# Two sections of a gated matrix product, from the third pair of tiles on as seven block products in place of eight

## The chip, the cores and the metric

The kernel runs on one core of one Trainium2 chip. The metric is device time in microseconds (us): before the change the median of three runs is 464.86 us (463.56 to 466.47). The trace comes from one profiled execution of 464.70 us, of which 461.9 us lie between its first and last instruction.

## The reference, cut to what matters

The input `x` holds 64 sequences of 32 rows by 512 features. For each sequence two low-rank adapters are picked by an index, and the rows go through a gated block with a residual, and after it through a small mix of the 32 rows that is also picked by an index:

```
gate = x @ W_gate.T + 0.5 * (x @ A_gate[i].T) @ B_gate[i].T      # 512 -> 1376
up   = x @ W_up.T   + 0.5 * (x @ A_up[i].T)   @ B_up[i].T        # 512 -> 1376
act  = silu(gate) * up
h    = x + act @ W_down.T + 0.5 * (act @ A_down[i].T) @ B_down[i].T   # 1376 -> 512
out  = h + einsum('bct,bcd->bdt', h, weights[c])
```

All of it is float32. The kernel keeps that accuracy by splitting every operand into a high part, which TensorE multiplies at its fast rate, and a low part that holds the rest; each product is three: high by high, high by low, low by high.

## The kernel before, in words

Four sequences make a tile of 128 rows, and two tiles (t = 0 and 1) make a pair; there are eight pairs. The 1376 columns of gate and up are cut into three sections of 352, 512 and 512 columns (s = 0, 1, 2). A pair therefore has six units, in the order (s, t) = (0,0), (0,1), (1,0), (1,1), (2,0), (2,1). The first half of the kernel, called gate/up here, runs over the eight pairs; pair 0 is written out by hand, because the weights land and are split during it. The second half runs over the 16 tiles with W_down.

A unit is `base` (L888) on TensorE: for gate and for up four slices of 128 features, three matmuls each, so 24 matmuls, into one PSUM bank for gate and one for up. The units of section 0 also compute the adapters' first product `t` beside gate, with 480 columns in place of 352. One unit later `lora` (L924) adds four matmuls with the gathered rows of B (`b_gu`). Then ScalarE applies silu (`silu`, L476), VectorE multiplies by up (L672, `gating`) and turns 32 by 32 blocks (L676) into `staging`, from where SyncE's queue spills them to DRAM (`spill`, L280).

The rows of B come through GpSimd's queue (`gather_b`): one gather for each pair, section and tile, into `b_raw[t]`. ScalarE writes the high part into `b_gu[t]` and VectorE finishes it (`split_b`, L434 and L622). There is one buffer of each per tile, so the next gather of that tile waits until VectorE has finished `split_b` of the section before. The rows of A (`gather_a`) are eight gathers for each pair. GpSimd works through one fixed list; for pair pr it is

```
gather_a(pr+1, 0) x4, gather_a(pr+1, 1) x4,
gather_b(pr, 1, 0), gather_b(pr, 1, 1), gather_b(pr, 2, 0), gather_b(pr, 2, 1),
gather_b(pr+1, 0, 0), gather_b(pr+1, 0, 1)
```

The last of them waits for `split_b(pr, 2, 1)` of VectorE. Each engine executes its own list in program order, and semaphores tie the lists together; a wait holds up everything behind it on that engine. The order on ScalarE and VectorE is that of `pair` on each of them. x transposed is loaded a pair ahead (`load_xT`) and split (`split_x`). W_down is loaded in eleven chunks and split during pairs 0 and 1 (`load_down`, `split_weights`).

Of the kernel before, what the change touches and what calls it, by code (L numbers as in the profile page):

```python
# [11 lines left out]
P = 128  # L12
# [31 lines left out]
PIECES += [("down", c, 0) for c in range(NC)]  # L44
# [7 lines left out]
def build(nc, x, xT, w_gate, w_up, w_down, a_gu_rows, a_dn_rows, b_rows0, b_rows1, b_rows2, b_dn_rows, mix_rows,  # L52
# [4 lines left out]
    with ExitStack() as ctx:  # L57
# [10 lines left out]
        with ExitStack() as ramp:  # L68
            gu_landing = sb("gu_landing", [P, GU_PIECES * PIECE], F32, ramp)
        wd_hi = sb("wd_hi", [P, NC, WD], F32R)  # L70
        wd_lo = sb("wd_lo", [P, NC, WD], F32R)
        landing = sb("landing", [P, SLOTS * PIECE])
# [7 lines left out]
        xT_lo = [sb(f"xT_lo{t}", [P, KH * P], F32R) for t in range(2)]  # L80
        act = [sb(f"act{i}", [P, 512]) for i in range(2)]
# [14 lines left out]
        with ExitStack() as first_half:  # L96
            w_hi, w_lo = {}, {}
            for s, (_, n) in enumerate(SECTIONS):
                for m in ("gate", "up"):
                    cols = W0 if m == "gate" and s == 0 else n  # L100
                    w_hi[m, s] = sb(f"w_{m}_hi{s}", [P, KH, cols], F32R, first_half)
                    w_lo[m, s] = sb(f"w_{m}_lo{s}", [P, KH, cols], F32R, first_half)

        actT_hi, actT_lo = [None, None], [None, None]
        for e in range(2):
            actT_hi[e] = sb(f"actT_hi{e}", [P, NC, P], F32R)
            actT_lo[e] = sb(f"actT_lo{e}", [P, NC, P], F32R)
        actT_raw = [landing[:, 0:NC * P], sb("actT_raw1", [P, NC * P])[:, :]]
        a_dn_raw = [landing[:, NC * P:NC * P + TILE_SEQS * A_DN].rearrange("p (q c) -> p q c", q=TILE_SEQS),
                    sb("a_dn_raw1", [P, TILE_SEQS, A_DN])[:, :, :]]  # L110
        x_sb = [sb(f"x_sb{e}", [P, H]) for e in range(2)]
        last_mix_w = sb("last_mix_w", [P, P])
        h_hi = sb("h_hi", [P, H], F32R)
        h_lo = sb("h_lo", [P, H], F32R)
        out_sb = [sb(f"out_sb{e}", [P, H]) for e in range(2)]
        b_dn_raw = [sb(f"b_dn_raw{e}", [P, H]) for e in range(2)]
        b_dn = sb("b_dn", [P, H], F32R)
# [3 lines left out]
        tdT_lo = sb("tdT_lo", [P, P], F32R)  # L121

        banks = [ctx.enter_context(nc.psum_tensor(f"bank{i}", [P, 512], F32)) for i in range(8)]
        ps_gate, ps_up = banks[0:3] + [banks[6]], banks[3:6] + [banks[7]]
        ps_down = [[banks[6], banks[7]], [banks[0], banks[3]]]
        ps_mix = banks[1]
        last_mix = [banks[1], banks[4]]
# [3 lines left out]
        wd_landed = [sem(f"wd_landed{i}") for i in range(SLOTS)]  # L131
# [96 lines left out]
        def slot_view(n):  # L228

            m, at, k = PIECES[n]  # L230
            if m == "down":
                rows_, i = CHUNKS[at][1], at % SLOTS
                return (landing[0:rows_, i * PIECE:i * PIECE + H],
                        lambda part: {"hi": wd_hi, "lo": wd_lo}[part][0:rows_, at, RR:RR + H])
            return (gu_landing[:, n * PIECE:n * PIECE + SECTIONS[at][1]],
                    lambda part: w_block({"hi": w_hi, "lo": w_lo}[part], m, at)[:, k, own_cols(m, at)])

        def wd_a(w, e):

            c = slice(0, RR) if e == 0 else slice(RR + H, WD)  # L240
            return w[:, :, c].rearrange("p c (q r) -> p q c r", q=TILE_SEQS)
# [18 lines left out]
        def _(sp):  # L260
            def load_xT(pr, t):
                reached(sp, xT_ready[t], pr)
                sp.dma_start(xT_raw[t][:, :], xT[bass.ds((2 * pr + t) * P, P), :]).then_inc(xT_landed[t], 16)

            def load_gate_up(n0, n1):
                for n in range(n0, n1):
                    m, s, k = PIECES[n]
                    c0, cols = SECTIONS[s]
                    src = {"gate": w_gate, "up": w_up}[m][:, KH * c0 + k * cols:KH * c0 + (k + 1) * cols]
                    sp.dma_start(slot_view(n)[0], src).then_inc(gu_landed[n], 16)  # L270

            def load_down(c0, c1):
                for c in range(c0, c1):
                    if c >= SLOTS:
                        sp.wait_ge(w_ready, GU_PIECES + c - SLOTS + 1)
                    f0, rows_ = CHUNKS[c]
                    sp.dma_start(slot_view(GU_PIECES + c)[0], w_down[f0:f0 + rows_, :])\
                        .then_inc(wd_landed[c % SLOTS], 16)

# [11 lines left out]
            def pair(pr, first=False, last=False, down=()):  # L291
# [5 lines left out]
                for s in range(2):  # L297
                    for c0, c1 in down[s:s + 1]:
                        load_down(c0, c1)
                    if last and s == 1:  # L300
                        sp.wait_ge(w_ready, len(PIECES))
                        load_actT(0, 0)
                    spill(pr, s)
# [29 lines left out]
            pair(0, first=True, down=[(0, SLOTS)])  # L333
            pair(1, down=[(SLOTS, SLOTS + 3), (SLOTS + 3, NC)])
            with sp.Fori(2, PAIRS - 1) as pr:
                pair(pr)
            pair(PAIRS - 1, last=True)

            sp.wait_ge(wide_done, 1)
            load_x(0, 0)  # L340
            load_actT(1, 1)
# [24 lines left out]
        def _(pool):  # L366
# [51 lines left out]
            pool.wait_ge(w_ready, len(PIECES))  # L418
            gather_a_dn(0)
            pool.wait_ge(wide_done, 1)  # L420
            gather_a_dn(1)
            gather_b_dn(0)
# [9 lines left out]
        def _(sc):  # L432
# [20 lines left out]
            def split_weights(n0, n1):  # L453
                for n in range(n0, n1):
                    raw, to = slot_view(n)
                    if n < GU_PIECES:
                        sc.wait_ge(gu_landed[n], 16)
                    else:
                        c = n - GU_PIECES
                        if c == 0:  # L460
                            sc.wait_ge(w_ready, GU_PIECES)
                        sc.wait_ge(wd_landed[c % SLOTS], 16 * (c // SLOTS + 1))
                    hi(to("hi"), raw).then_inc(w_hi_ready, 1)
# [6 lines left out]
            def silu(pr, k):  # L470
# [3 lines left out]
                sc.wait_ge(section_done[t], NS * pr + s + 1)  # L474
# [4 lines left out]
            def pair(pr, last=False, down=()):  # L479
# [4 lines left out]
                for k in range(2):  # L484
                    silu(pr, k)
                    split_b(pr, 1, k)
                    for n0, n1 in down[k:k + 1]:
                        split_weights(n0, n1)
# [3 lines left out]
                for k in range(2, 4):  # L492
                    silu(pr, k)
                    split_b(pr, 2, k - 2)
                    for n0, n1 in down[k:k + 1]:
                        split_weights(n0, n1)
                    if not last:
                        split_x(pr + 1, k - 2)
                if not last:
                    silu(pr, 4)  # L500
                    split_b(pr + 1, 0, 0)
# [33 lines left out]
            d = GU_PIECES  # L535
            pair(1, down=[(d, d + 3), (d + 3, d + 6), (d + 6, d + 9), (d + 9, d + 11)])
            with sc.Fori(2, PAIRS - 1) as pr:
                pair(pr)
            pair(PAIRS - 1, last=True)

            def split_a_dn(m, e):
                sc.wait_ge(a_dn_landed[e], nth(64, m, e))
                reached(sc, down_done, m - 1)
                hi(wd_a(wd_hi, e), a_dn_raw[e].rearrange("p q (c r) -> p q c r", c=NC)).then_inc(a_dn_hi_ready, 1)
# [31 lines left out]
            sc.wait_ge(wide_done, 1)  # L576
# [3 lines left out]
            silu(PAIRS - 1, 5)  # L580
            split_actT(1, 1)
# [34 lines left out]
        def _(ve):  # L616
# [16 lines left out]
            def split_a(pr, t):  # L633
                ve.wait_ge(a_hi_ready[t], pr + 1)
                lo(a_part(w_lo, t), a_raw[t][:, :, :].rearrange("p q (k c) -> p q k c", k=KH), a_part(w_hi, t))\
# [7 lines left out]
            def split_weights(n0, n1):  # L643
                for n in range(n0, n1):
                    raw, to = slot_view(n)
                    ve.wait_ge(w_hi_ready, n + 1)
                    lo(to("lo"), raw, to("hi")).then_inc(w_ready, 1)
# [20 lines left out]
            def gating(pr, k):  # L668
                s, t = UNITS[k]
                n = SECTIONS[s][1]  # L670
                ve.wait_ge(silu_ready, NU * pr + k + 1)
                nc.vector.tensor_tensor(act[k % 2][:, 0:n], act[k % 2][:, 0:n], ps_up[bank_set(pr, k)][:, 0:n], ALU.mult)\  # L672
                    .then_inc(act_ready, 1)
                reached(ve, spilled[s], 64 * pr)
# [4 lines left out]
            def pair(pr, last=False, down=()):  # L679
# [6 lines left out]
                for k in range(2):  # L686
                    gating(pr, k)
                    split_b(pr, 1, k)
                    for n0, n1 in down[k:k + 1]:
                        split_weights(n0, n1)  # L690
# [3 lines left out]
                for k in range(2, 4):  # L694
# [442 lines left out]
```

## Time and profile before

| | |
|---|---|
| median of three runs | 464.86 us |
| profiled execution | 464.70 us, span 461.9 us |
| TensorE (PE) busy | 451.3 us, 98% |
| VectorE (DVE) busy | 286.7 us, 62% |
| ScalarE (ACT) busy | 185.9 us, 40% |
| GpSimd (POOL) busy | 220.1 us, 48% |

Busy time is the time in which an engine has an instruction under way. Matmuls are pipelined, each is shown longer than the distance to the next, so the distance between two starts is what one costs. PEld is the loading of the stationary operand. A POOL entry is the issue of a gather and not its transfer. A note in square brackets at the end of a row is the engine's idle time before it and what ended it.

### The profile page before, as it was taken

How to read it: one execution, taken by the hardware profiler on the slowest of the kernel's cores; microseconds unless marked ns; L12 is line 12 of the kernel's file. 1: busy time of each engine (PE TensorE's matmuls, PEld its weight loads, DVE VectorE, ACT ScalarE, POOL GpSimd, SP SyncE). 2: the span in 40 equal slices, each digit the busy share in tenths (PEclk: the TensorE clock that was granted, in tenths of full speed). 3: DMA queues.
4: the chain of work that ended last, by engine and by line, in shares of the span. 5: the costliest groups of instructions: out<-in, count | busy, mean ns of one | idle time of the engine just before them, and what ended most of it. 6: DMA issues, size and time to landing. Idle time of an engine off the chain costs nothing.

```text
span 461.9 us, 7531 instructions
## 1 busy us (share of the span) xinstructions
PE 451.3 (98%) x2537; PEld 406.5 (88%) x2537; DVE 286.7 (62%) x545; ACT 185.9 (40%) x352; POOL 220.1 (48%) x212
## 2 busy tenths in 40 slices
PE   4999999999999999999999999999999999999997
PEld 4977888888888888888888888899999999999996
DVE  5759758745555545646546463567676667676665
ACT  6646356333332333323324332434543454543441
POOL 3763731641632542542451114777666656666310
PEclk9999999999999999999999999999999999999999
DMA  8985667555555555553654456697665666655521
GB/s 261 380 289 158 184 175 244 150 154 154 150 153 153 147 156 139 158 160 122 170 152 135 108 137 174 161 288 213 190 179 172 192 202 197 194 176 171 165 90 45
DMA packets 93407, 80.85 MB, mean 175 GB/s; under 512 B 50928, under 2 KB 75888, under 8 KB 93392
## 3 DMA queue, kind: packets, MB, share of 16 engines
q1 hardware_dynamic: 80304, 43.60, 33.6%
q0 software_dynamic: 12800, 36.98, 26.4%
q8 instruction: 7, 0.11, 0.1%
q10 hardware_dynamic: 288, 0.10, 0.1%
q14 instruction: 8, 0.07, 0.0%
HBM read 65.18 MB, written 15.47 MB: 175 GB/s over the span
## 4 chain that ended last, share of the span: by engine, by line
PE 92%; DMA 2%; POOL 2%; issue 1%; DVE 1%; ACT 1%; SPq 0%
PE bank L970 28%; PE bank L883 16%; PE bank L884 16%; PE bank L885 16%; PE bank L933 4%; PE bank L934 4%; POOL a_raw L368 2%; PE bank L1001 2%; DMA b_raw<-in_b_rows,rows 2%; PE bank L981 2%; PE bank L986 1%; PE bank L987 1%; DMA xT_raw<-in_xT 1%; PE bank L988 1%; ACT b_gu L434 0%
## 5 line engine op out<-in xcount | busy, mean ns | idle before, releaser
L368 POOL DMA_INDIRECT b_raw<-in_b_rows,rows x48 | 47.7, 993 | 141.1 <-DVE b_gu L622 136.6
L883 PE MATMUL bank<-w_gate_hi,xT_hi 128*128 128x512 f32 (+3 forms) x200 | 77.1, 385 | 7.0 <-DVE w_gate_lo L618 6.2
L368 POOL DMA_INDIRECT a_raw<-in_a_gu_rows,rows x64 | 68.7, 1073 | 25.9 <-issue 19.2
L884 PE MATMUL bank<-w_gate_lo,xT_hi 128*128 128x512 f32 (+3 forms) x200 | 76.8, 384 | 0.0
L885 PE MATMUL bank<-w_gate_hi,xT_lo 128*128 128x512 f32 (+3 forms) x200 | 76.6, 383 | 0.0
L622 DVE SCALAR_TENSOR_TENSOR b_gu<-b_raw,low_rows,b_gu 128x1024 fp32r<-128x1024 f32 (+1 forms) x48 | 54.8, 1142 | 30.5 <-ACT b_gu L434 30.5
L883 PE MATMUL bank<-w_up_hi,xT_hi 128*128 128x512 f32 (+1 forms) x192 | 71.0, 370 | 0.0
L884 PE MATMUL bank<-w_up_lo,xT_hi 128*128 128x512 f32 (+1 forms) x192 | 70.8, 369 | 0.0
L885 PE MATMUL bank<-w_up_hi,xT_lo 128*128 128x512 f32 (+1 forms) x192 | 70.8, 369 | 0.0
L970 PE MATMUL bank<-wd_hi,actT_lo 128*128 128x288 f32 (+1 forms) x330 | 70.7, 296 | 0.0
L970 PE MATMUL bank<-wd_hi,actT_hi 128*128 128x288 f32 (+1 forms) x330 | 70.3, 294 | 0.0
L970 PE MATMUL bank<-wd_lo,actT_hi 128*128 128x288 f32 (+1 forms) x330 | 70.3, 295 | 0.0
L434 ACT ACTIVATE b_gu<-b_raw 128x1024 fp32r<-128x1024 f32 (+1 forms) x48 | 46.3, 964 | 31.0 <-DMA b_raw<-in_b_rows,rows 31.0
L672 DVE TENSOR_TENSOR act<-act,bank 128x512 f32<-128x512 f32 (+1 forms) x48 | 30.2, 630 | 42.4 <-ACT act L476 42.1
L970 PEld LDWEIGHTS bank<-wd_hi,actT_hi 128*128 128x128 f32 (+1 forms) x330 | 53.9, 189 | 1.3
L970 PEld LDWEIGHTS bank<-wd_hi,actT_lo 128*128 128x128 f32 (+1 forms) x330 | 52.9, 188 | 0.0
L970 PEld LDWEIGHTS bank<-wd_lo,actT_hi 128*128 128x128 f32 (+1 forms) x330 | 52.7, 188 | 0.0
L883 PEld LDWEIGHTS bank<-w_gate_hi,xT_hi 128*128 128x128 f32 x200 | 38.0, 190 | 14.7 <-issue 5.2
L476 ACT ACTIVATE act<-bank 128x512 f32<-128x512 f32 (+1 forms) x48 | 26.4, 552 | 56.8 <-PE bank L934 56.6
L885 PEld LDWEIGHTS bank<-w_gate_hi,xT_lo 128*128 128x128 f32 x200 | 38.1, 191 | 6.8
L884 PEld LDWEIGHTS bank<-w_gate_lo,xT_hi 128*128 128x128 f32 x200 | 38.2, 191 | 6.4
L884 PEld LDWEIGHTS bank<-w_up_lo,xT_hi 128*128 128x128 f32 x192 | 36.6, 191 | 5.4
(81 smaller groups left out, 709.2 us busy)
## 6 DMA issues: line engine op xcount, KB each, us to landing
actT_dram<-staging SPq DMA_DIRECT2D x64, 128.0 KB, 2.4
landing<-actT_dram SPq DMA_DIRECT2D x8, 640.0 KB, 5.3
actT_raw<-actT_dram SPq DMA_DIRECT2D x8, 640.0 KB
x_sb<-in_x SPq DMA_DIRECT2D x16, 256.0 KB, 3.2
xT_raw<-in_xT SPq DMA_DIRECT2D x15, 256.0 KB, 3.8
out<-out_sb SPq DMA_DIRECT2D x15, 256.0 KB, 2.3
actT_dram<-staging SPq DMA_DIRECT2D x32, 88.0 KB, 3.6
landing<-in_w_down SPq DMA_DIRECT2D x10, 256.0 KB, 9.1
```

The lines of the kernel that those rows point to most:

```text
L368: return pool.indirect_dma_start(dst, None, src, bass.IndirectOffsetOnAxis(ap=rows[:, tile, col:col + 1], axis=0))
L434: return nc.scalar.activation(dst, src, ACT.Copy)
L476: nc.scalar.activation(act[k % 2][:, 0:n], ps_gate[bank_set(pr, k)][:, at:at + n], ACT.Silu)\
L622: return nc.vector.scalar_tensor_tensor(b, raw, low_rows[:, :], b.bitcast(F32), ALU.mult, ALU.subtract)
L672: nc.vector.tensor_tensor(act[k % 2][:, 0:n], act[k % 2][:, 0:n], ps_up[bank_set(pr, k)][:, 0:n], ALU.mult)\
L883: pe.matmul(out_, x_hi, hi, start=(first and k == 0), stop=False)
L884: pe.matmul(out_, x_hi, lo, start=False, stop=False)
L885: last = pe.matmul(out_, x_lo, hi, start=False, stop=(stops and k == KH - 1))
L933: pe.matmul(out_, tT_hi[t][:, g, :], b, start=False, stop=False, skip_group_check=True)
L934: last = pe.matmul(out_, tT_lo[t][:, g, :], b, start=False, stop=True, skip_group_check=True)
L970: last = pe.matmul(ps_down[e][half][:, 0:HALF], a[e][0:n, c, :], w[0:n, c, at:at + HALF], start=(c == 0 and a is actT_hi and w is wd_hi), ...
L981: last = pe.matmul(out_, td[:, :], b_dn[:, cols], start=False, stop=(td is tdT_lo), skip_group_check=True)
```

## The change

From pair 2 on, sections 1 and 2 of both tiles are one product of 2 by 2 blocks: the two tiles by the two halves of the 512 features, times the two halves of the features by the two sections. Eight block products become seven (Winograd's form), for gate and for up. A block product is two slices of three matmuls of 512 columns. Pairs 0 and 1 stay as they were ("plain"); in pair 1 the four extra combinations of weight blocks (t1 to t4) are summed and half of them split, and in pair 2 the rest. For each fast pair VectorE forms four sums of x in place (`sum_x`), both engines split them (`split_s`), ScalarE copies product 7 to SBUF and product 1 from one PSUM bank to another (`copy_p7`, `copy_p1`), and VectorE adds parts across PSUM banks (`add_u3`, `add_u7`). W_down is loaded and split in the last pair. GpSimd's list of gathers for the pairs is unchanged. The core of the diff:

```diff
+            def product(out_, x_hi, x_lo, half, f, m, first):      # TensorE
+                for j in range(2):
+                    ... three matmuls of 512 columns
+            def fast_pair(pr, final=False):
+                base(pr, 0)
+                lora(pr - 1, 5)
+                base(pr, 1, final=final)
+                lora(pr, 0)
+                pe.wait_ge(s_ready, pr - PLAIN + 1)
+                pe.wait_ge(act_ready, NU * pr)
+                for i, m in enumerate(MATRICES):
+                    product(ps[m][2][:, :], s_hi[1], s_lo[1], 0, "t3", m, True).then_inc(p7_done, 1)
+                lora(pr, 1)
+                for m in MATRICES:
+                    product(ps[m][0][:, :], xT_hi[0], xT_lo[0], 0, "b11", m, True).then_inc(p1_done, 1)
+                pe.wait_ge(b_ready[0], NS * pr + 2)
+                for i, m in enumerate(MATRICES):
+                    pe.wait_ge(p1_copied, fast(pr, i))
+                    p2 = product(ps[m][0][:, :], xT_hi[0], xT_lo[0], 1, "b21", m, False)
+                    lora_half(ps[m][0][:, :], 0, i, PIECE)
+                for m in MATRICES:
+                    product(ps[m][3][:, :], s_hi[0], s_lo[0], 0, "t2", m, False).then_inc(p6_done, 1)
+                for i, m in enumerate(MATRICES):
+                    pe.wait_ge(u3_ready, fast(pr, i))
+                    product(ps[m][3][:, :], s_hi[1], s_lo[1], 1, "t1", m, False).then_inc(p5_done, 1)
+                pe.wait_ge(b_ready[1], NS * pr + 2)
+                ... P4 ("t4") and lora_half of unit 3, gate and up
+                pe.wait_ge(b_ready[0], NS * pr + 3)
+                ... P3 ("b22", waits for u7_ready) and lora_half of unit 4, gate and up
+            pe.wait_ge(act_ready, NU * PAIRS - 1)                   # ahead of the first W_down tile

+            def fast_pair(pr, first=False, last=False):             # ScalarE
+                silu(pr - 1, 4)
+                if first:
+                    split_forms(4, 6)
+                split_s(pr)
+                split_b(pr, 0, 0)
+                split_t(pr, 0)
+                silu(pr - 1, 5)
+                split_b(pr, 0, 1)
+                split_t(pr, 1)
+                silu(pr, 0)
+                split_b(pr, 1, 0)
+                copy_p7(pr)
+                silu(pr, 1)
+                split_b(pr, 1, 1)
+                copy_p1(pr)
+                ...
+            def fast_pair(pr, first=False, last=False):             # VectorE
+                gating(pr - 1, 4)
+                if first:
+                    split_forms(4, 6)
+                split_s(pr)
+                mask_t(pr, 0)
+                split_t(pr, 0)
+                split_b(pr, 0, 0)
+                gating(pr - 1, 5)
+                mask_t(pr, 1)
+                split_t(pr, 1)
+                split_b(pr, 0, 1)
+                gating(pr, 0)
+                split_b(pr, 1, 0)
+                gating(pr, 1)
+                split_b(pr, 1, 1)
+                ...
+                gate(pr, 2)
+                add_u3(pr, 0)
+                turn(pr, 2)
+                add_u3(pr, 1)
+                if last:
+                    split_down(0, 2)
+                add_u7(pr, 0)
+                add_u7(pr, 1)
+                if not last:
+                    split_x(pr + 1, 0)
+                split_b(pr, 2, 0)
+                if last:
+                    split_down(2, 9)
+                gating(pr, 3)
+                if not last:
+                    split_x(pr + 1, 1)
+                    sum_x(pr + 1)
+                split_b(pr, 2, 1)
+                if last:
+                    split_down(9, NC)
+            def sum_x(pr):          # four operations of 256 columns, each waits for the one before
+                ...
+            def plain_pair(pr):     # VectorE, pair 1: sum_weights("t3"), ("t1"), ("t2"), ("t4"),
+                ...                 # split_forms(0, 2), split_forms(2, 4), sum_x(pr + 1) among the old steps
 
+            def load_down():        # SyncE, in the last pair; was five chunks in pair 0 and six in pair 1
+                sp.wait_ge(wide_done, 1)
+                for c in range(NC):
+                    ...
```

## Rows read from the trace of the kernel before

**Rows 1.** Page, part 1: busy time, share of the span, instructions.

```profile
PE 451.3 (98%) x2537; PEld 406.5 (88%) x2537; DVE 286.7 (62%) x545; ACT 185.9 (40%) x352; POOL 220.1 (48%) x212
```

**Rows 2.** Windows: pair 4 of gate/up; length, busy us per engine, clock, DMA.

```profile
191.40:227.18 35.78, 35.78 (x170) 30.62 (x169) 19.24 (x31) 11.72 (x18) 14.46 (x15) 1.00 0.52 147
```

**Rows 3.** Timeline, TensorE, pairs 3 and 4: start us, us, operation.

```profile
178.68 0.39 PE L883 MATMUL bank<-w_gate_hi,xT_hi 128*128 128x512 f32 x1
...
184.12 0.39 PE L933 MATMUL bank<-b_gu,tT_hi 128*128 128x512 f32 x1
...
191.37 0.38 PE L883 MATMUL bank<-w_gate_hi,xT_hi 128*128 128x480 f32 x1
...
195.87 0.39 PE L933 MATMUL bank<-b_gu,tT_hi 128*128 128x512 f32 x1
...
201.32 0.32 PE L933 MATMUL bank<-b_gu,tT_hi 128*128 128x352 f32 x1
...
201.97 0.39 PE L883 MATMUL bank<-w_gate_hi,xT_hi 128*128 128x512 f32 x1
```

**Rows 4.** Timeline, VectorE, from the last split_b of pair 3 on.

```profile
187.36 1.24 DVE L622 SCALAR_TENSOR_TENSOR b_gu<-b_raw,low_rows,b_gu 128x1024 fp32r<-128x1024 f32 x1
...
192.28 0.69 DVE L672 TENSOR_TENSOR act<-act,bank 128x512 f32<-128x512 f32 x1 [0.18 <-ACT act L476]
193.07 0.71 DVE L676 STREAM_TRANSPOSE staging<-act 128x512 f32<-128x512 f32 x1
193.71 0.91 DVE L622 SCALAR_TENSOR_TENSOR b_gu<-b_raw,low_rows,b_gu 128x704 fp32r<-128x704 f32 x1
194.53 0.48 DVE L657 TENSOR_TENSOR t_gu<-bank,mask 128x128 f32<-128x128 f32 x2
...
196.06 0.42 DVE L618 TENSOR_TENSOR tT_lo<-tT_raw,tT_hi 128x256 fp32r<-128x256 f32 x1 [0.57 <-ACT tT_hi L434]
```

**Rows 5.** Timeline, GpSimd: issue of gather_b(4,0,1), eight gather_a later gather_b(4,1,0).

```profile
188.87 0.95 POOL L368 DMA_INDIRECT b_raw<-in_b_rows,rows  x1 [5.40 <-DVE b_gu L622]
...
201.17 0.94 POOL L368 DMA_INDIRECT b_raw<-in_b_rows,rows  x1 [0.30 <-issue]
```

**Rows 6.** Timeline, ScalarE: split_b(4,1,0), silu, split_b(4,1,1), two split_a.

```profile
207.15 1.06 ACT L434 ACTIVATE b_gu<-b_raw 128x1024 fp32r<-128x1024 f32 x1 [4.44 <-DMA b_raw<-in_b_rows,rows]
208.28 0.47 ACT L476 ACTIVATE act<-bank 128x352 f32<-128x352 f32 x1
208.64 1.05 ACT L434 ACTIVATE b_gu<-b_raw 128x1024 fp32r<-128x1024 f32 x1
209.59 1.14 ACT L434 ACTIVATE w_gate_hi<-a_raw 128x512 fp32r<-128x512 f32 x2
```

**Rows 7.** Tile b_raw: gathers from issue to landing, whole kernel.

```profile
DMA to landing us min/median/max: 3.4/4.9/8.5
```

**Rows 8.** Tile a_raw: issue of its gathers, ns min/median/max, first and last start.

```profile
L368 POOL DMA_INDIRECT a_raw<-in_a_gu_rows,rows x64: 940/946/1564, 7.2 to 235.3; - x64
```

**Rows 9.** Groups by form: subtractions of 1280 and 512 columns on VectorE.

```profile
L618 DVE TENSOR_TENSOR actT_lo<-actT_raw,actT_hi 128x1280 fp32r<-128x1280 f32 x8 | 11.9, 1492 | 8.8 <-ACT actT_hi L434 8.8
...
L618 DVE TENSOR_TENSOR wd_lo<-landing,wd_hi 128x512 fp32r<-128x512 f32 x10 | 6.4, 685 | 1.7 <-ACT wd_hi L434 1.7
```

**Rows 10.** Timeline, TensorE, start of the kernel: its only long idle time.

```profile
5.18 0.63 PE L883 MATMUL bank<-w_gate_hi,xT_hi 128*128 128x352 f32 x1 [5.18 <-DVE w_gate_lo L618]
...
7.39 0.66 PE L883 MATMUL bank<-w_gate_hi,xT_hi 128*128 128x352 f32 x1 [0.99 <-DVE w_gate_lo L618]
...
12.84 0.44 PE L883 MATMUL bank<-w_up_hi,xT_hi 128*128 128x352 f32 x1
```

**Rows 11.** Windows at the start; columns as in Rows 2.

```profile
9.00:11.00 2.00, 2.00 (x8) 2.00 (x8) 1.15 (x4) 1.22 (x3) 1.70 (x2) 1.00 1.02 349
```

**Rows 12.** Timeline, TensorE: first matmul of the W_down half.

```profile
299.62 0.42 PE L970 MATMUL bank<-wd_hi,actT_hi 128*128 128x288 f32 x2
```

More of the change, by code:

```diff
@@ L105, in build @@
[L105 to L112, printed above, removed]
@@ L289, in spill, with pair @@
                         .then_inc(spilled[s], 16)
-            def pair(pr, first=False, last=False, down=()):
+            def pair(pr, first=False, last=False):
                 if not last:
@@ L297, in pair @@
                 for s in range(2):
[L298 to L301, printed above, removed]
+                    if last and s == 0:
+                        load_down()
                         load_actT(0, 0)
@@ L534, in _ @@
             split_b(1, 0, 0)
[L535 to L539, printed above, removed]
+            plain_pair(1)
+            fast_pair(2, first=True)
+            with sc.Fori(3, PAIRS - 1) as pr:
+                fast_pair(pr)
+            fast_pair(PAIRS - 1, last=True)
             def split_a_dn(m, e):
@@ L649, in mask_t, with add_u7 @@
+            def add_u7(pr, i):
+                m = MATRICES[i]
+                ve.wait_ge(p5_done, fast(pr, i))
+                nc.vector.tensor_tensor(ps[m][2][:, :], ps[m][3][:, :], e_sb[i][:, :], ALU.add).then_inc(u7_ready, 1)
             def mask_t(pr, t):
@@ L677, in gating, with plain_pair @@
                     .then_inc(act_turned, 1)
-            def pair(pr, last=False, down=()):
+            def gating(pr, k):
+                gate(pr, k)
+                turn(pr, k)
+            def plain_pair(pr):
                 mask_t(pr, 0)
@@ L917, in base @@
                     up.then_inc(xT_used[t], 1)
+            def product(out_, x_hi, x_lo, half, f, m, first):
+                for j in range(2):
+                    k = 2 * half + j
+                    xs = [x_[:, k * P:(k + 1) * P] for x_ in (x_hi, x_lo)]
+                    hi, lo = (form[f, m, part][:, j, :] for part in ("hi", "lo"))
+                    pe.matmul(out_, xs[0], hi, start=(first and j == 0), stop=False, skip_group_check=True)
+                    pe.matmul(out_, xs[0], lo, start=False, stop=False, skip_group_check=True)
+                    last = pe.matmul(out_, xs[1], hi, start=False, stop=(j == 1), skip_group_check=True)
+                return last
             def t_alone(t):
```

406 lines of the change are left out of this document (285 added, 121 removed).

## Prediction

> **What bounds the kernel now.** I read the busy shares first: TensorE is busy 98% of the span, the other engines at most 62% [rows 1]. The windows over one pair say the same of gate/up: 35.78 us a pair, TensorE busy for all of them, VectorE for 19.2 [rows 2]. The timeline shows what a matmul of 512 columns costs: 24 of them take 184.12 - 178.68 = 5.44 us, 0.227 each [rows 3]. So fewer matmuls would be time gained, as long as nothing else becomes the bound. The candidate is the gather of the rows of B. GpSimd issues gather_b(4,1,0) at 201.17, 9.8 us after the pair's first matmul at 191.37, because eight gathers of A go ahead of it [rows 3, 5], and ScalarE stands idle for 4.44 us until it has landed [rows 6]. That costs nothing today: unit (1,0) needs the rows only at its lora, which comes after base of unit (1,1). In the new order they are needed much earlier.
>
> **What is removed.** Per fast pair 8 x 12 = 96 matmuls become 7 x 12 = 84, so 12 x 0.227 = 2.72 us, 16.3 us over six pairs; a fast pair has 33.06 us of TensorE work. Taken alone this gives 464.7 - 16.3 = 448.4.
>
> **What is moved: the loop through the gathers.** Let t0 be the end of VectorE's split_b(pr-1,2,1), which releases GpSimd's gather_b(pr,0,1).
> - GpSimd starts 0.27 later (187.36 + 1.24 = 188.60, then 188.87) [rows 4, 5]. The list of gathers is not changed: eight gathers of A, then gather_b(pr,1,0), 12.30 later [rows 5].
> - From that issue to ScalarE's split_b: 207.15 - 201.17 = 5.98 [rows 5, 6], so t0 + 18.55.
> - Behind split_b(pr,1,0) on ScalarE now wait copy_p7 (two operations), silu, split_b(pr,1,1) and copy_p1. From start to start a split_b takes 0.95, a silu 0.36, a 512 copy about 0.5 [rows 6]; a copy from PSUM is not in the trace, and I price it as those of SBUF. With 0.6 for the last: 0.97 + 1.0 + 0.36 + 0.95 + 0.6 = 3.88.
> - Product 2 on TensorE waits for copy_p1. With 0.25 for the first weight load it starts at t0 + 22.68. VectorE's split_b(pr,1,0), for which it waits too, is done by t0 + 20.9.
> - From there: product 2 with lora 3.63, product 6 2.72, product 5 2.72, product 4 with lora 3.63: 12.70. add_u3 is ready in time: product 6's gate half ends 4.99 after product 2's start, and with 0.27 for tail and semaphore and two operations of about 0.69 the up half is done at 7.4, when product 5's up half is due at 7.7. This holds unless writing PSUM costs 0.3 more per operation.
> - Then VectorE: 0.27, gating(pr,3) 1.43 [rows 4], split_x 0.79, the four steps of sum_x 1.93 (256 columns cost 0.42 on the line through 512 and 1280 columns [rows 9], 0.1 for each wait on itself [rows 4]), split_b(pr,2,1) 1.24: 5.66. That is the next t0.
>
> Sum: 22.68 + 12.70 + 5.66 = **41.04 us a pair**, against 35.78. TensorE starts a pair 2.05 before its t0 (product 3 takes 3.63 of the 5.66) and needs 16.69 up to the end of product 1 (4.50 + 6.10 + 2.72 + 0.65 + 2.72) [rows 3], so it is through at t0 + 14.64 and stands for 8.0 us. In the kernel before t0 lies 2.8 us ahead of the pair's first matmul, now 2 behind it: the last split_b has moved behind sum_x, and unit (1,1) ends later in the pair.
>
> **What hides.** split_s (VectorE 1.3, ScalarE 1.1) is done near t0 + 2.8, product 7 starts at t0 + 8.5; with that cover gone it would cost its 2.4. add_u7 and split_x stand ahead of split_b(pr,2,0), which ends 0.8 before product 3 wants it. load_xT now waits on SyncE for split_s, and the spill of section 2 stands behind it; x is wanted some 24 us later and the spill's data are turned only at t0 + 7, so both cost nothing.
>
> **Entry, pair 1 and 2.** VectorE gets in pair 1 eight sums and four splits of 1024 columns (1.14 each from start to start by the same line), sum_x 2.0, less eleven splits of W_down at 0.61. From the end of split_b(1,1,0), 18.1 us into the pair [rows 3, 6], its list runs without a gap: 13.7 for sums and splits, 3.95 for three gatings, 3.5 for three split_b, 4.5 for split_a, split_x and sum_x, so gating(1,4) starts at 43.4, where TensorE wanted its result for base(2,1) at 41.2. Then t3's splits, split_s, the masks and split_b follow in 13.3, so split_b(2,0,1) ends at 56.7; gather_b(2,1,1) waits for it: 0.27 + 5.98 + 0.95 + 0.6 + 0.25 and product 2 starts at 64.7, where dense work would have it at 52.5.
>
> **Exit, pair 7.** No gathers of A stand in the way, but gather_b(7,1,1) waits for split_b(7,0,1), 12.0 into the pair, so product 2 starts at 20.1. W_down's chunks are on SyncE behind one spill only and I take them as landed. Their splits stand on VectorE: after the last add_u7 at 30.1, split_b 1.16, seven splits 4.3, gating 1.43, split_b 1.16, two splits 1.2, split_a_dn 0.8, split_actT 1.6, then gating(7,4) 0.69, for which the W_down half waits: it starts 42.6 into the pair, where before it was 36.7.
>
> **The sum.** From the start of pair 1 to the W_down half: 64.7 + 4 x 41.04 + 16.32 (product 2 to the end of pair 6) + 42.6 = 287.8, before 7 x 35.78 + 0.92 = 251.4 (it ends at 299.62 [rows 12]). That is 36.4 us more: 501.1. The W_down half itself is left as it was, its operands alone lie elsewhere.
>
> **TensorE's pace after a stall.** The only long idle time in this trace is the 5.18 us ahead of the first matmul. After it 18 matmuls of 352 columns take 12.84 - 7.39 = 5.45 us, where 352 columns take 0.163 later [rows 3, 10]: 1.2 columns a nanosecond in place of 2.4, a loss of 2.5 us. Yet the granted clock in that stretch reads 1.00 [rows 11]. I take the spacing over the column: five stalls of 4 to 8 us (pairs 2 to 6), each followed by product 2 inside the loop, lose 5 x 2.5 = 12.5 us. The ends are nothing (as for the idle times under 1 us) and 3.8 (half of the 7.66 from the first matmul at 5.18 to 12.84).
> The Trainium skill, TensorE: Matmul & The Clock Gate, section on HAM oscillation, says that a TensorE left waiting falls back to half its clock and has to be busy for a while before it gets it back; by that page the sum is 513.6, by the clock column alone 501.1, and the spacing agrees with the page.
>
> **Forecast: 501.1 + 12.5, rounded 514 us.** The profiled execution (464.70) stands 0.16 below the median, so the sum needs no correction.
>
> **Rivals.**
> 1. Same loop, full pace: after a mid-kernel stall TensorE goes on at 0.227. For it speaks the clock of 1.00 [rows 11], against it the spacing [rows 10]: 501.
> 2. GpSimd is slowed as well: VectorE's split_s and sum_x subtract from SBUF to SBUF while the gathers of A are issued, and some issues already take 1.56 in place of 0.946 [rows 8]. Four more of those in each of five trains add 4 x 0.62 x 5 = 12: 526. Against it: most of the gathers run beside VectorE work today at the median.
> The Trainium skill, SBUF — State Buffer, section Who interferes with whom, has such a rule: a VectorE instruction with two SBUF inputs and a GpSimd instruction that reads SBUF lock each other out; no run here shows which of the two waits.
> 3. The other side: the rows of B are there in time, and TensorE stays dense. This needs ScalarE's split_b(pr,1,0) by t0 + 10.5 (14.64 less 3.88 and 0.25), but the gather is only issued at t0 + 12.57. Even the fastest landing of 3.4 [rows 7] after an issue of 0.94 leaves a pair at 39.4. It would decide if the nine issues took 0.5 us in place of 1.37. Then there remain the late entry (7.5 without the gather) and the exit (5.3): 448.4 + 12.8 = 461; if VectorE's list were hidden as well, 448.
>
> **How the numbers follow.** Forecast 0.57, rival 1 0.22, rival 2 0.10, rival 3 0.07 (0.03 of it faster by over 1%), something between 0.04. The landing time is the widest term inside them: with 0.94 + 4.9, the median [rows 7], it is 0.1 shorter, with the fastest 1.6 a pair, some 8 to 10 us in all, with 8.5 longer by 3.5. So 490 (rival 1 with fast landings) to 527 (rival 2, or the forecast with slower ones). One per cent, 4.6 us, is about what a measurement of this kernel can tell from no change: faster 0.03, within 0.05, slower 0.92.
>
> **What would show it.** A fast pair of 40 to 44 us in the windows; one idle time of TensorE of some 8 us in it, ahead of product 2, its releaser ScalarE's copy of product 1; ScalarE idle for b_raw's DMA ahead of split_b(pr,1,0), about 18.5 us after t0; matmuls about 0.43 apart after the stall; pair 7 shorter than the five before it, and a wait of TensorE ahead of the W_down half. A fast pair of 33 to 36 us, or product 2 held by something other than the gather, would make this prediction wrong.

## The result, and the profile after

The changed kernel takes **499.34 us** in the median of nine runs (498.02 to 502.08), the kernel before 464.4 us (ten runs, 463.55 to 466.47) on the same chip: ratio 1.0752, 95% interval 1.0728 to 1.0775. It is slower. The profiled execution took 498.26 us, its span is 496.4.

The page of the kernel after, part 1 (busy us, share of the span, instructions; against [rows 1]):

```profile
span 496.4 us, 7586 instructions
...
PE 449.6 (91%) x2465; PEld 399.6 (81%) x2465; DVE 337.1 (68%) x621; ACT 211.5 (43%) x396; POOL 220.6 (44%) x212
```

The 72 matmuls are gone, 2537 to 2465, yet TensorE's busy time fell by 1.7 us only where 16.3 of work were removed, and the span grew by 34.5. So TensorE both waits and works more slowly. For what it waits, the list of its waits says (line, releaser: us in total, times, longest):

```profile
PE bank L1156 <- ACT bank L488: 24.3, 6, 5.1
...
PE bank L1178 <- DVE b_gu L743: 6.2, 4, 3.5
PE bank L1259 <- DVE act L848: 3.0, 1, 3.0
```

Six times product 2 (L1156) waits for ScalarE's copy of product 1 (L488), once in each fast pair. The windows of the kernel after cut the span at product 2 of pairs 2 to 7 and at the first matmul of W_down; the last two are a stretch behind the wait of pair 4 and one behind that of pair 7. Columns as in [rows 2]; the last three are granted clock, DMA share and GB/s.

```profile
109.36:149.13 39.77, 33.65 (x156) 28.21 (x157) 26.68 (x43) 16.41 (x27) 13.77 (x14) 1.00 0.48 131
149.13:188.69 39.56, 34.83 (x156) 29.36 (x157) 24.62 (x41) 14.63 (x25) 14.19 (x14) 0.93 0.47 133
188.69:229.24 40.55, 35.50 (x157) 29.85 (x157) 24.62 (x41) 14.63 (x25) 14.19 (x14) 0.92 0.48 130
229.24:269.98 40.74, 35.68 (x156) 29.97 (x156) 24.60 (x41) 14.62 (x25) 14.18 (x14) 0.92 0.46 130
269.98:307.94 37.96, 35.80 (x156) 30.14 (x157) 24.88 (x41) 14.95 (x25) 6.05 (x6) 0.93 0.54 157
307.94:331.86 23.92, 19.41 (x76) 15.25 (x76) 17.96 (x26) 13.19 (x22) 12.88 (x12) 0.89 0.72 213
331.86:496.40 164.54, 161.62 (x1169) 158.82 (x1169) 110.27 (x256) 68.53 (x166) 91.69 (x85) 0.99 0.58 173
188.70:193.10 4.40, 4.40 (x10) 3.46 (x11) 2.17 (x3) 2.00 (x4) 1.35 (x1) 0.50 1.00 227
...
309.50:312.80 3.30, 3.30 (x9) 2.64 (x8) 0.00 (x0) 0.60 (x1) 2.39 (x4) 0.51 1.08 356
```

The four periods from product 2 of pair 2 to that of pair 6 last 39.6 to 40.7 us where a pair took 35.78 [rows 2], with no engine busy throughout; the one into pair 7, which has no gathers of A in it, lasts 37.96. The granted clock is 0.50 behind the wait of pair 4, the lower of TensorE's two levels (1.2 of 2.4 GHz). TensorE's timeline of the kernel after there (against [rows 3]; start us, us, operation, idle before and its releaser):

```profile
183.57 0.39 PE L1158 MATMUL bank<-b_up_hi,xT_lo 128*128 128x512 f32 x1
188.69 0.79 PE L1156 MATMUL bank<-b_gate_hi,xT_hi 128*128 128x512 f32 x1 [4.74 <-ACT bank L488]
189.28 0.63 PE L1157 MATMUL bank<-b_gate_lo,xT_hi 128*128 128x512 f32 x1
189.71 0.63 PE L1158 MATMUL bank<-b_gate_hi,xT_lo 128*128 128x512 f32 x1
...
193.12 0.47 PE L1158 MATMUL bank<-b_up_hi,xT_lo 128*128 128x512 f32 x1
193.43 0.39 PE L1156 MATMUL bank<-b_up_hi,xT_hi 128*128 128x512 f32 x1
193.66 0.39 PE L1157 MATMUL bank<-b_up_lo,xT_hi 128*128 128x512 f32 x1
```

After 4.74 us of idleness ten steps take 4.43 us, 0.59 the first and 0.43 most of the others, and only then 0.23 again. What TensorE waited for is followed back on VectorE's, GpSimd's and ScalarE's timelines of the kernel after (against [rows 4 to 6]):

```profile
167.26 0.43 DVE L803 TENSOR_TENSOR xT_raw<-xT_raw 128x256 f32<-128x256 f32 x1
167.60 1.28 DVE L743 SCALAR_TENSOR_TENSOR b_gu<-b_raw,low_rows,b_gu 128x1024 fp32r<-128x1024 f32 x1
...
207.83 1.28 DVE L743 SCALAR_TENSOR_TENSOR b_gu<-b_raw,low_rows,b_gu 128x1024 fp32r<-128x1024 f32 x1
```

```profile
169.15 0.95 POOL L423 DMA_INDIRECT b_raw<-in_b_rows,rows  x1 [5.44 <-DVE b_gu L743]
170.41 1.28 POOL L423 DMA_INDIRECT a_raw<-in_a_gu_rows,rows  x1 [0.30 <-issue]
...
180.96 0.94 POOL L423 DMA_INDIRECT b_raw<-in_b_rows,rows  x1 [0.30 <-issue]
```

```profile
184.82 1.06 ACT L488 ACTIVATE b_gu<-b_raw 128x1024 fp32r<-128x1024 f32 x1 [6.75 <-DMA b_raw<-in_b_rows,rows]
185.78 0.58 ACT L488 ACTIVATE e_sbgate<-bank 128x512 f32<-128x512 f32 x1
186.26 0.59 ACT L488 ACTIVATE e_sbup<-bank 128x512 f32<-128x512 f32 x1
186.74 0.47 ACT L570 ACTIVATE act<-bank 128x352 f32<-128x352 f32 x1
187.08 1.07 ACT L488 ACTIVATE b_gu<-b_raw 128x1024 fp32r<-128x1024 f32 x1
188.03 1.09 ACT L488 ACTIVATE bank<-bank 128x512 f32<-128x512 f32 x2
```

Read in order of time, this is one closed loop. VectorE ends split_b(3,2,1) at 167.60 + 1.28 = 168.88 (t0). GpSimd starts gather_b(4,0,1) 0.27 later and, eight gathers of A after it, gather_b(4,1,0) at 180.96. ScalarE idles 6.75 us until it has landed, then five operations go ahead of copy_p1 (split_b(4,1,0), the two of copy_p7, silu, split_b(4,1,1)), and product 2 starts at 188.69. Behind it lies all that VectorE needs for split_b(4,2,1), whose end at 209.11 is the next t0: a loop of 40.2 us.

### The profile page after: what moved, and what is told of

The parts are those of the page before. It is cut to its first block, busy times and chain, and to the rows that moved or that the text cites. A ratio compares the mean times of both kernels' runs of the same rounds, so it can differ in the third digit from the quotient of the medians.

```text
span 496.4 us, 7586 instructions
## 1 busy us (share of the span) xinstructions
PE 449.6 (91%) x2465; PEld 399.6 (81%) x2465; DVE 337.1 (68%) x621; ACT 211.5 (43%) x396; POOL 220.6 (44%) x212
## 4 chain that ended last, share of the span: by engine, by line
PE 48%; DVE 9%; POOL 7%; issue 5%; DMA 5%; ACT 2%; DVEq 0%; ACTq 0%
PE bank L1259 27%; POOL a_raw L423 7%; PE bank L1156 5%; DMA b_raw<-in_b_rows,rows 5%; PE bank L1157 4%; PE bank L1158 4%; DVE b_gu L743 2%; PE bank L1289 2%; PE bank L1269 1%; DVE act L848 1%; DVE wd L739 1%; PE bank L1178 1%; PE bank L1179 1%; DVE staging L856 1%; POOL b_raw L423 1%
## 5 line engine op out<-in xcount | busy, mean ns | idle before, releaser
L1259 PE MATMUL bank<-wd,actT_hi 128*128 128x288 f32 x660 | 115.6, 298 | 3.0 <-DVE act L848 3.0
L1259 PEld LDWEIGHTS bank<-wd,actT_hi 128*128 128x128 f32 x660 | 98.8, 191 | 4.7 <-DVE act L848 3.4
L423 POOL DMA_INDIRECT a_dn_raw<-in_a_dn_rows,rows x64 | 65.4, 1022 | 22.2 <-issue 19.2
L1259 PE MATMUL bank<-wd,actT_lo 128*128 128x288 f32 (+1 forms) x330 | 71.4, 298 | 0.0
L488 ACT ACTIVATE b_gu<-b_raw 128x1024 fp32r<-128x1024 f32 (+1 forms) x48 | 46.3, 964 | 49.2 <-DMA b_raw<-in_b_rows,rows 45.5
L1259 PEld LDWEIGHTS bank<-wd,actT_lo 128*128 128x128 f32 (+1 forms) x330 | 53.7, 191 | 0.0
L1178 PE MATMUL bank<-b_gu,tT_hi 128*128 128x512 f32 (+1 forms) x96 | 37.1, 386 | 6.4 <-DVE b_gu L743 6.2
L739 DVE TENSOR_TENSOR actT_lo<-actT_raw,actT_hi 128x1280 fp32r<-128x1280 f32 (+1 forms) x32 | 27.0, 886 | 14.2 <-ACT actT_hi L488 14.2
L1179 PE MATMUL bank<-b_gu,tT_lo 128*128 128x512 f32 (+1 forms) x96 | 36.3, 378 | 0.0
L1111 PE MATMUL bank<-w_gate_hi,xT_hi 128*128 128x480 f32 (+2 forms) x72 | 27.2, 378 | 8.4 <-DVE w_gate_lo L739 6.3
L1156 PE MATMUL bank<-b_gate_hi,xT_hi 128*128 128x512 f32 x24 | 12.2, 507 | 24.3 <-ACT bank L488 24.3
L856 DVE STREAM_TRANSPOSE staging<-act 128x512 f32<-128x512 f32 (+1 forms) x48 | 31.4, 655 | 4.0
L488 ACT ACTIVATE tdT_hi<-tdT_raw 128x128 fp32r<-128x128 f32 x16 | 5.0, 311 | 64.1 <-DVE tdT_raw L1016 64.1
L1156 PEld LDWEIGHTS bank<-b_gate_hi,xT_hi 128*128 128x128 f32 x24 | 5.5, 228 | 27.6 <-ACT bank L488 24.3
```

Source lines behind the costliest of these rows:

```text
L423: return pool.indirect_dma_start(dst, None, src, bass.IndirectOffsetOnAxis(ap=rows[:, tile, col:col + 1], axis=0))
L488: return nc.scalar.activation(dst, src, ACT.Copy)
L739: return nc.vector.tensor_tensor(dst, src, hi_part.bitcast(F32), ALU.subtract)
L856: nc.vector.transpose(staging[s][:, :, t, :], act[k % 2][:, 0:n].rearrange("p (j c) -> p j c", c=BLOCK))\
L1111: pe.matmul(out_, x_hi, hi, start=(first and k == 0), stop=False)
L1156: pe.matmul(out_, xs[0], hi, start=(first and j == 0), stop=False, skip_group_check=True)
```

## The experiments

All are edits of the changed kernel. Ratios are to the kernel before, timed together with the edit (its median was 464.2 to 464.7 us each time); microseconds off are against the 499.34 of the changed kernel.

**Is the order on GpSimd the cause?** Only its list in pairs 2 to 6 changes (ahead of gather_b(pr,1,0) stand three gathers of A in place of eight):

```
- gather_a(pr+1, 0) x4; gather_a(pr+1, 1) x4; gather_b(pr, 1, 0); gather_b(pr, 1, 1)
+ gather_a(pr+1, 0) x3; gather_b(pr, 1, 0); gather_a(pr+1, 0) x1; gather_a(pr+1, 1) x2
+ gather_b(pr, 1, 1); gather_a(pr+1, 1) x2
```

> Only GpSimd's list is changed in the fast pairs: three gathers of A, gather_b(pr,1,0), three of A, gather_b(pr,1,1), two of A. Theory (the loop through the gathers sets the pair): gather_b(pr,1,0) is issued some 5 us after t0 in place of 12, product 2 waits under 1 us, a fast pair takes 33 to 35 us in place of 39.6 to 40.7, so four loops of 6 us less and no half pace: 472 us (467 to 480). Rival (VectorE's longer list or ScalarE's copies set the pair, the gather only happens to be late too): over 490 us, with product 2 still waiting 3 us or more.

Measured 477.23 us (474.63 to 479.65), ratio 1.0256 [1.0206, 1.0306]: 22.1 us off with the same work. It is within the range, 5 above the value. GpSimd's, ScalarE's and TensorE's timelines of this run say what is left:

```profile
171.30 0.94 POOL L423 DMA_INDIRECT b_raw<-in_b_rows,rows  x1 [0.30 <-DVE b_gu L757]
...
176.52 0.95 POOL L423 DMA_INDIRECT b_raw<-in_b_rows,rows  x1 [0.30 <-issue]
```

```profile
180.80 1.06 ACT L502 ACTIVATE b_gu<-b_raw 128x1024 fp32r<-128x1024 f32 x1 [2.43 <-DMA b_raw<-in_b_rows,rows]
181.76 1.06 ACT L502 ACTIVATE bank<-bank 128x512 f32<-128x512 f32 x2
```

```profile
182.39 0.50 PE L1170 MATMUL bank<-b_gate_hi,xT_hi 128*128 128x512 f32 x1 [1.63 <-ACT bank L502]
```

The first gather of section 1 is in time now. Tile 1's, issued at 176.52, holds ScalarE at split_b(4,1,1) until 180.80, and copy_p1 stands behind that split: a wait of 1.63 us that the expectation had not seen.

**ScalarE: copy_p1 ahead of split_b(pr,1,1)** (`copy_p1(pr)` one line up).

> Only ScalarE's order is changed: copy_p1 ahead of split_b(pr,1,1). Theory: the loop loses the 0.95 us of that split_b, in four to five pairs: 495 us (493.5 to 496.5), the gather of section 1 still ends the wait. Rival (the copies are what product 2 waits for, not the gather ahead of them): the copy is then made when product 1 is done, some 3 us earlier, and the time falls by 12 us or more.

Measured 494.18 us (492.39 to 496.93), ratio 1.0648 [1.0589, 1.0707]: 5.2 us off, the value that was expected, but not where it was expected. Inside the loop the edit does what the theory says at its own place: from the start of ScalarE's split_b(pr,1,0) to product 2 it takes 2.92 us in each of pairs 3 to 6, where the changed kernel took 3.87. Yet the four periods shrank by 1.4 us in all (160.6 to 159.2): in pair 2 product 5 now waits 2.69 us for VectorE's addition in place of 1.02, and behind product 2 of pairs 3 to 5 another 0.9 us is lost. Of the 4.9 us between the two profiled spans the larger part, 3.4, lies behind product 2 of pair 6; windows of this run from product 2 of pair 6 on (in the kernel after 37.96 and 23.92):

```profile
268.10:304.22 36.12, 36.12 (x156) 30.57 (x157) 25.16 (x42) 14.87 (x24) 6.51 (x7) 0.91 0.51 142
304.22:326.56 22.34, 17.68 (x77) 14.00 (x75) 18.70 (x26) 14.38 (x23) 14.09 (x12) 0.98 0.88 259
```

There product 2 waits no longer, since copy_p1 doesn't stand behind the split of tile 1's rows, which land last in this pair. That the sum came out at the expected 495 is luck in part.

**VectorE: split_b(pr,2,1) ahead of split_x and sum_x.**

> Only VectorE's order is changed: split_b(pr,2,1) ahead of split_x(pr+1,1) and sum_x. Theory: split_b(pr,2,1) releases the train of gathers, so the whole train comes 2.5 us earlier in each of four loops: 489 us (486 to 492), with the same work on every engine. Rival (the train is bound by GpSimd's own issue or by the transfers, not by its release): 499 us, unchanged.

Measured 485.59 us (483.8 to 489.62), ratio 1.0461 [1.0388, 1.0535], 0.4 below the range: 13.7 us off, where four pairs by about 2.5 make 10. In the profiled runs the four periods from product 2 of pair 2 to that of pair 6 shrank by 9.7 us in sum (160.62 to 259.90 - 108.98 = 150.92), so the loop gave what was expected. Another 1.6 lies in the profile in pair 7, at the entry and in the W_down half (span 496.4 to 485.1, 11.3 in all); the medians differ by 2.4 more, which I can't place.

**Is the slow pace behind the wait real?** TensorE repeats product 1 (gate, up, up again) in pairs 3 to 6: 72 more matmuls, put where it would stand idle.

```
+ for m in ("gate", "up", "up"):
+     product(ps[m][0][:, :], xT_hi[0], xT_lo[0], 0, "b11", m, True)
```

> In pairs 3 to 6 TensorE computes product 1 more than once: gate, up and up again ahead of gate and up, 18 matmuls (4.1 us) more a pair, into the same banks, with the same values. They fall into the idle time of 4.7 to 5.1 us ahead of product 2. Theory (the idle time makes TensorE fall to half clock, and that costs 2.2 us a pair inside the loop): the granted clock stays at 1.00, product 2 runs at 0.227 a matmul, and 72 matmuls more make the kernel faster: 490.5 us (488 to 493). Rival (the clock falls for another reason, or the half pace is not on the path): 499 us or more.

Measured 488.75 us (486.69 to 489.62), ratio 1.0533 [1.0493, 1.0574]: more work, and 10.6 us less time. (Pair 2 is written ahead of the loop over pairs for this.) The windows of this run (pair 4's period, and the stretch behind its product 2):

```profile
185.89:224.32 38.43, 37.44 (x174) 31.66 (x174) 24.61 (x41) 14.63 (x25) 14.23 (x14) 1.00 0.49 137
185.90:190.30 4.40, 4.40 (x19) 3.66 (x20) 2.54 (x4) 2.93 (x6) 1.36 (x1) 1.00 0.94 226
```

The clock stays at 1.00, 19 matmuls start in 4.40 us where 10 did, and the period is 40.55 - 38.43 = 2.1 us shorter. The price is read best from product 2 to the next t0, a stretch without the gather: pairs 3 to 6 take 18.27 to 18.31 us for it in this run and 19.75 to 20.73 in the changed kernel, so half pace costs 1.5 to 2.5 us a pair, 2.1 in the mean. Four times that is 8.4 of the 11.5 us between the two profiled spans. Another 1.7 lie ahead of product 2 of pair 2, which the edit does not touch and where the runs that leave this stretch as it is differ by up to 1.9 us (product 2 starts at 107.69 to 109.62).

**Why did the gather land sooner than predicted?** The forecast took 5.98 us from the kernel before; after, the four in pairs 3 to 6 took 4.22, 3.86, 4.18 and 4.20 (from issue to ScalarE's split_b). In the kernel before, SyncE's four spills of section 2 run beside this gather (issued from 199.51 on, the gather at 201.17); after, they start at 175.79, 5.2 us ahead of it. Here SyncE waits for product 7 first (four spills a pair by its timeline, not the 12 of the expectation):

```
+ sp.wait_ge(p7_done, fast(pr, 1))
  spill(pr - 1, 2)
```

> The changed kernel, but in pairs 3 to 6 SyncE holds back the 12 spills of the previous pair's third section until product 7 is done, so that they run beside the gather of the tile 0 B rows of section 1 that stands at the end of GpSimd's train (as they did in the kernel before, where that gather took 5.98 us to land; in the changed kernel they are over before it, and it took 3.86). Theory (the landing is longer because of the spills beside it): the four landings go back to 5.5 to 6.2 us, each pair's loop is 1.7 to 2.3 us longer, 499.3 + 6.8 to 9.2 = 506 to 508.5 us. Rival (the landing depends on something else, such as the gathers that are queued ahead of it on the same queue): landings stay at 3.7 to 4.2 us and the time at 498 to 501.

Measured 502.31 us (501.42 to 504.83), ratio 1.0799 [1.0766, 1.0832], between the two expectations. The landings were 5.94, 4.99, 6.08 and 5.54 us. Pair 5's is read from issue to split_b on GpSimd's and ScalarE's timelines of this run:

```profile
225.99 0.94 POOL L425 DMA_INDIRECT b_raw<-in_b_rows,rows  x1 [0.30 <-issue]
```

```profile
232.07 1.06 ACT L490 ACTIVATE b_gu<-b_raw 128x1024 fp32r<-128x1024 f32 x1 [8.98 <-DMA b_raw<-in_b_rows,rows]
```

Over the four that is 6.1 us more, and the profiled execution is 504.83 - 498.26 = 6.6 us longer. The medians differ by 3.0 only, so between executions the effect varies. The DMA engines' busy share within the landing, which was 0.92 in the kernel before and 0.62 after, is 0.88 for pair 5 of this run. That spills beside a gather lengthen its landing here is shown; that they account for all of the 5.98 is not.

**The exit.** VectorE splits three chunks of W_down ahead of gating(7,3) and the others after gating(7,4); ScalarE's last chunks come after silu(7,4).

```
- split_down(2, 9); gating(7, 3); ...; split_b(7, 2, 1); split_down(9, NC); ...; gating(7, 4)
+ split_down(2, 5); gating(7, 3); ...; split_b(7, 2, 1); ...; gating(7, 4); split_down(5, NC)
```

> The changed kernel, but VectorE splits only three chunks of W_down ahead of gating(7,3) and the rest after gating(7,4); ScalarE's last chunks come after silu(7,4). Theory (the 1.52 and 2.99 us that TensorE waits at the end of pair 7, and the half pace at which the W_down half starts, come from the chunk splits standing ahead of the last gatings on VectorE): the waits shrink by about 3.4 us and up to 2.3 us of half pace goes, 494 to 496 us. Rival (the splits only change places and the W_down half then waits for the chunks): 498 to 501.

Measured 492.95 us (492.15 to 494.29), ratio 1.0611 [1.0575, 1.0648]: 6.4 us off, 1 better than the range. TensorE's timeline at the start of W_down, first of the kernel after, then of this run:

```profile
331.86 1.33 PE L1259 MATMUL bank<-wd,actT_hi 128*128 128x288 f32 x4 [2.99 <-DVE act L848]
```

```profile
327.25 0.79 PE L1257 MATMUL bank<-wd,actT_hi 128*128 128x288 f32 x4 [1.30 <-DVE act L847]
```

The wait shrank from 2.99 to 1.30, the one of 1.52 ahead of it is gone, and four matmuls take 0.79 us in place of 1.33, so the W_down half runs at full pace from its start: 489.6 - 327.25 = 162.35 us, in place of 164.54. From product 2 of pair 7 on 7.3 us are gained in the profiled runs, and 1.0 is lost in the periods before.

**Do the orders add up?** All four together, then two alone:

> The changed kernel with four orders at once: the interleaved gather list of GpSimd in pairs 2 to 6, ScalarE's copy of product 1 ahead of the second B split, VectorE's split of the third section's B rows ahead of the sums of x, and the later W_down splits. Theory (TensorE's wait ahead of product 2 is the only thing that keeps a fast pair from its own matmuls, and these orders take it away): pairs of 33 to 34 us in place of 39.6 to 40.7, no half pace after them, 499.3 - 4 x 6.9 - 4 in pair 7 - 5 at the exit = 463, range 457 to 467. Rival (another wait takes its place, the gains do not add: the three that touch the pair are worth 22.1 + 5.2 + 13.7 us singly): pairs of 35 us or more, 470 to 477.

> The changed kernel with two of the orders only: the interleaved gather list and ScalarE's copy of product 1 ahead of the second B split. Theory (in the run with the gather list alone the wait of 1.6 to 1.9 us ahead of product 2 is the copy standing behind that split, whose own gather landed last): pairs of 33.1 us in place of 35.0 to 36.7, 477.2 - 9 = 468 us, range 465 to 471, and VectorE's order in the pair is then worth nothing more. Rival (the two do not add: the first gather, still issued behind three others after VectorE's late split, holds product 2): 473 to 478.

All four: 462.38 us (460.8 to 463.68), ratio 0.9954 [0.9935, 0.9973]. GpSimd's and ScalarE's order alone: 467.22 (465.77 to 468.14), ratio 1.0047 [1.0026, 1.0067]. Both lie within 1 us of the expected value. One period of either, from the windows of the first and of the second:

```profile
178.01:211.06 33.05, 33.05 (x157) 28.38 (x156) 24.65 (x40) 14.93 (x24) 14.43 (x15) 1.00 0.56 160
```

```profile
146.24:179.30 33.06, 33.06 (x158) 28.37 (x156) 24.56 (x40) 14.92 (x24) 14.33 (x15) 1.00 0.58 161
```

TensorE is busy for every microsecond, and a pair takes the 33.06 us of its own matmuls. Two orders are enough for that; VectorE's, worth 13.7 us alone, adds nothing inside a pair once the other two stand. Most of the 4.8 us between the two medians lies at the exit: TensorE still waits 1.65 and 3.00 us there in the second, 1.30 in the first (of 6.5 us between the profiled spans 5.2 stand behind product 2 of pair 7, 1.3 ahead of product 2 of pair 2). In both runs no wait of product 2 is left.

**The entry.** VectorE forms four sums of pair 1 ahead of split_b(1,1,0), in the 4.2 us in which it waits for that gather (`sum_weights("t3")` and `("t1")` up). Then, on top of that, the splits of product 4's weights go behind the two add_u3 of pair 2 on VectorE and behind silu(2,2) on ScalarE (`split_forms(6, 8)` down).

> As the run with all four orders, and in pair 1 VectorE forms the sums for product 7's and product 5's weights (4 of 2.35/2 us each, 4.7 us together) ahead of its split of the B rows of section 1, in the 4.2 us in which it waits for their gather. Theory (the entry's waits of 0.35, 1.67 and 3.48 us come from VectorE being behind by those sums): 3 to 5 us less than the run without this edit, 458 (452 to 463). Rival (the entry's waits are set by the landing of the B rows and ScalarE): the same time as without it, within 1 us.

> As the run with the four orders and the early sums, and in pair 2 the splits of product 4's weights stand behind the two additions ahead of product 5 on VectorE, and behind silu(2,2) on ScalarE. Theory (TensorE's wait of 3.54 us ahead of product 5 of pair 2 comes from VectorE's additions standing behind those splits): the wait and the half pace behind it go, 457.2 - 3.5 - 1 to 2 = 452.5 us, range 450 to 455. Rival (product 4 then waits for its weights instead): 456 to 458.

The first: 457.23 us (456.68 to 459.26), ratio 0.9847 [0.981, 0.9885], 5.2 us less than without it; the wait of 1.41 ahead of base(2,1) is gone and that of lora(2,0) fell from 3.49 to 1.70. But product 5 of pair 2 now waits 3.54 in place of 2.69, for the additions behind product 4's splits. Both edits: **454.56 us** (453.71 to 458.52), ratio **0.9797** [0.9761, 0.9833], the best version: 2% below the kernel before. The wait of product 5 is gone. The time came out 2 above the expected value: waits of 0.88 us at product 3 and 0.27 at product 2 of pair 2 are new, and the one at the second tile of W_down grew from 0.21 to 0.81, some 1.7 us together.

## Why the prediction was right, and where it was not

The forecast was 514, in a range of 490 to 527; 499.3 was measured. The sign, the closed loop and the place of the wait were right, its sizes too large. Against the profiled execution's 498.26, by stages (predicted, measured):

- **Start to product 2 of pair 2**: 48.25 + 64.7 = 113.0, measured 109.36, -3.6. Two of these are again the landing: gather_b(2,1,1) starts at 103.71 and ScalarE's split at 107.77, 4.06 in place of 5.98. Pair 1's list on VectorE did run late as said (waits of 0.35, 1.67 and 3.48 us); the run with the early sums shows it.
- **Four loops** (product 2 of pair 2 to that of pair 6): 4 x (41.04 + 2.5) = 174.2, measured 160.6, -13.5. The stall that was forecast at 8.0 us came out at 4.7 to 5.1, and ScalarE's split of the gathered rows 15.9 us behind t0 in place of 18.5. Pair 4's loop, term by term: release 0.27 (0.27); eight gathers of A 12.30 (11.81); **landing 5.98 (3.86)**; ScalarE and the start of product 2 4.13 (3.87); product 2 to the next t0, half pace included, 12.70 + 5.66 + 2.5 = 20.86 (20.42). The landing is the term that was mis-sized, 2.1 of 3.3 us in this pair and 1.9 a pair in the mean of four. I took it from the row of the same gather [rows 5, 6], which in the kernel before shares its time with spills that the change itself moves away. Of the 13.5 us the landings are 7.5, GpSimd's issues 2.0 and ScalarE 1.0; the last 3.1 lie behind product 2. There half pace was forecast at 2.5 us in each of pairs 2 to 6: pair 2 had none (its wait was 2.19 us), the other four 2.1 in the mean.
- **Product 2 of pair 6 to W_down**: 61.4, measured 61.9. The first part, to product 2 of pair 7, came 1.0 us early (37.96 for 38.9), since gather_b(7,1,1) was released 0.9 earlier; its landing was as forecast, 6.01 us, beside W_down's chunks, which SyncE issues from 299.78 on (the rows on GpSimd and ScalarE):

```profile
300.25 0.94 POOL L423 DMA_INDIRECT b_raw<-in_b_rows,rows  x1 [3.10 <-DVE b_gu L743]
...
306.26 1.06 ACT L488 ACTIVATE b_gu<-b_raw 128x1024 fp32r<-128x1024 f32 x1 [2.87 <-DMA b_raw<-in_b_rows,rows]
```

The rest came 1.4 late: half pace behind the wait of pair 7, only 2.16 us long (clock 0.51 from 309.50 to 312.80), where the forecast had full pace, and a wait of 1.52 at the last lora.
- **W_down half**: predicted as before (162.28), measured 164.54, +2.3: it starts at half pace, since TensorE had waited 2.99 us. I had said it was left as it was.
- Outside the span 1.9 us in place of 2.8. Sum: -3.6 - 13.5 + 0.5 + 2.3 - 0.9 = -15.2, from 513.6 to 498.4.

Two slips of the working change the forecast by 0.4 us at most: with the 18.1 the terms of VectorE's list in pair 1 add up to 43.75 and not 43.4, and by the rows 352 columns in 0.163 us are 2.2 columns a nanosecond, not 2.4; the loss of 2.5 us comes from the spacings themselves.

**The rivals.** Rival 1 (full pace after a stall) gave 501, nearer to the measured time than the forecast, and its mechanism is refuted by rows: the window behind pair 4's wait reads 0.50, and keeping TensorE busy gave 10.6 us back, 8.4 of them in these stretches. Two errors met there: about 8.4 us of half pace in pairs 3 to 6 that it left out against landings that were too long. The Trainium skill, TensorE: Matmul & The Clock Gate, section on HAM oscillation, which says that a waiting TensorE loses half its clock, is borne out by these rows: 0.50 behind the waits of pairs 4 to 6, 4.74 to 5.06 us long. In the granted clock of the start [rows 11] the loss did not show; behind the waits inside the kernel it does. Rival 2 (GpSimd's issues slowed): the nine issues from 169.15 to 180.96 took 11.81 us, less than the 12.30 of before, and as much in pairs 3, 5 and 6, so no. Rival 3 (rows of B in time): no in this kernel, but that is what the reordered one does, and its 448 for a dense kernel with hidden lists is 6.6 below the best version measured.

**How the 16.3 us were lost.** They were there: in the reordered versions a pair takes 33.06 us in place of 35.78. In the changed kernel as it stands the loop takes 40.2, since the new order of products wants the rows of section 1 earlier, while the gathers of A still go first.

## What to carry to other kernels

An idle wait on an engine that costs nothing ([rows 6]) can be one end of a loop: before an order of work is changed, add up the chain from the release of a buffer through the queue, the landing and the splits to the next release, and compare the sum with the bound engine's work per turn. A landing taken from a trace holds together with the transfers that ran beside it there: here the same gather took 3.9 to 4.2 us, and 5.0 to 6.1 with spills beside it. If a loop is longer than the work, look for the items on each queue that are ahead of the critical one without need: here two changes of order gave back 32 us with not one matmul fewer.

## What the runs showed that was not expected

- How long a wait was does not by itself tell whether half pace follows. In the kernel after, the clock read 0.51 behind 2.16 us in pair 7, while behind 2.19 in pair 2 TensorE went on at full pace. In the run with the new gather list, 1.63 us ahead of product 2 of pair 4 were followed by full pace, 1.76 in pair 5 by half pace at first. Windows behind product 2, one of the kernel after (pair 2), then two of that run (pairs 4 and 5):

```profile
109.36:113.80 4.44, 4.44 (x19) 3.68 (x20) 2.66 (x3) 3.15 (x5) 0.94 (x1) 1.00 1.02 275
```

```profile
182.40:186.80 4.40, 4.40 (x19) 3.66 (x20) 2.51 (x4) 2.93 (x6) 0.94 (x1) 1.00 0.77 222
217.50:221.90 4.40, 4.39 (x13) 3.49 (x14) 2.15 (x3) 2.10 (x4) 0.94 (x1) 0.66 0.71 221
```

What decides between them is open.
- 72 additional matmuls made the kernel 10.6 us faster.
- VectorE's gain depends on the rest: 13.7 us for one split moved up, and no shorter pair from it once two other queues were in order.
